# Normed context loops: root, key bias and small SBUF operations moved to GpSimd

**Profiler page.** The page is one execution under the profiler, slowest core; times in us unless marked ns, Lnnn a source line. Parts: engine busy times, 40 slices in busy tenths (PEclk is TensorE's granted clock), DMA queues, the critical chain, the costliest instruction groups (busy, mean ns, idle before and its releaser), DMA issues. The chain is left out here.

```text
span 3398.1 us, 34475 instructions
## 1 busy us (share of the span) xinstructions
PE 2928.2 (86%) x10306; PEld 1460.1 (43%) x10306; DVE 2306.3 (68%) x3705; ACT 1661.5 (49%) x3370; POOL 1177.2 (35%) x992
## 2 busy tenths in 40 slices
PE   7999999999798989999961349898967799999897
PEld 3344444443456654444440123333334344444564
DVE  4688888888265536888737657888876378885243
ACT  2555555555243225666620137676742166665243
POOL 0023333335200003666615004666761046665002
PEclk9999999999999989999985669999978799999998
DMA  2100000000060011110010100000000210100301
GB/s 109 38 0 20 20 20 20 20 0 11 18 177 1 1 71 41 40 40 30 1 64 12 40 10 20 11 11 11 1 18 29 84 51 30 40 30 1 115 1 44
DMA packets 73482, 110.50 MB, mean 33 GB/s; under 512 B 15792, under 2 KB 61776, under 8 KB 71888
## 3 DMA queue, kind: packets, MB, share of 16 engines
q1 hardware_dynamic: 73296, 108.29, 9.9%
HBM read 107.23 MB, written 1.05 MB: 32 GB/s over the span
## 5 line engine op out<-in xcount | busy, mean ns | idle before, releaser
L814 POOL TENSOR_TENSOR acc<-acc,probs 128x512 f32<-128x512 f32 (+2 forms) x768 | 982.3, 1279 | 739.9 <-ACT probs L635 708.5
L532 PE MATMUL psum<-probs,ctx_rows 128*128 128x512 f32 (+1 forms) x1248 | 634.1, 594 | 16.6 <-ACT probs L635 6.8
L515 PE MATMUL psum<-QT,ctxT 128*128 128x512 f32 (+1 forms) x1248 | 634.0, 594 | 3.2 <-PEq L56 1.9
L716 DVE TENSOR_TENSOR probs<-probs,psum 128x512 f32<-128x512 f32 (+2 forms) x832 | 557.7, 675 | 10.4 <-PE psum L556 10.1
L659 ACT COPY probs<-psum 128x512 f32<-128x512 f32 (+2 forms) x624 | 364.7, 585 | 275.4 <-PE psum L515 271.1
L470 PE MATMUL psum<-wk_sb,ctxT 128*128 128x512 f32 (+1 forms) x832 | 388.9, 595 | 11.9 <-ACT ksq L586 10.7
L532 PEld LDWEIGHTS psum<-probs,ctx_rows 128*128 128x128 f32 (+1 forms) x1248 | 234.1, 190 | 320.6 <-issue 283.7
L740 DVE SCALAR_TENSOR_TENSOR top<-psum,hidden,top 128x512 f32<-128x512 f32 (+1 forms) x384 | 287.5, 749 | 121.8 <-ACT probs L659 118.9
L586 ACT ACTIVATE ksq<-psum 128x1024 f32<-128x1024 f32 (+1 forms) x208 | 212.7, 1023 | 281.9 <-PE psum L470 281.0
L811 POOL COPY acc<-probs 128x512 f32<-128x512 f32 x64 | 39.5, 618 | 839.3 <-ACT probs L635 839.3
L635 ACT ACTIVATE probs<-probs,hidden 128x512 f32<-128x512 f32 (+1 forms) x416 | 299.0, 723 | 56.6 <-DVE probs L716 54.6
(11 more groups left out here) (440 smaller groups left out, 3888.7 us busy)
## 6 DMA issues: line engine op xcount, KB each, us to landing
ctx_rows<-in_ctx_rows SPq DMA_DIRECT2D x24, 832.0 KB, 4.6
ctxT<-in_ctx_T SPq DMA_DIRECT2D x24, 800.5 KB, 4.9
ctxT<-in_ctx_T SPq DMA_DIRECT2D x8, 792.5 KB, 4.3
wq_sb<-in_L_xattn_Wq SPq DMA_DIRECT2D x3, 2048.0 KB, 7.6
wo_sb<-in_L_xattn_Wo SPq DMA_DIRECT2D x3, 2048.0 KB, 9.9
wd<-in_L_ffn_wd SPq DMA_DIRECT2D x1, 3072.0 KB, 12.0
w_q<-in_L_attn_w_aq SPq DMA_DIRECT2D x8, 256.0 KB, 3.2
w_o<-in_L_attn_w_ao SPq DMA_DIRECT2D x1, 2048.0 KB, 10.4
```

Source lines behind the costliest of these rows:

```text
L515: nc.tensor.matmul(M.bank[i % BANKS][0:m, :], key, M.QT[:, s, HG * (g % U):HG * (g % U + 1), :], start=True, stop=True).then_inc(S["scored ...
L532: last = nc.tensor.matmul(M.bank[V_BANKS[g % len(V_BANKS)]], rows[0:m, s % 2, t, :], probs[0:m, j % RING, :], start=t == 0, stop=t == NT - 1)
L716: nc.vector.tensor_tensor(x, x, M.bank[M_BANKS[g % len(M_BANKS)]][0:m, :], ALU.subtract).then_inc(S["shifted"], 1)
L814: nc.gpsimd.tensor_tensor(a, a, x, ALU.add).then_inc(S["summed"], 1)
```

**Timings so far.**

| | before |
|---|---|
| time, median of 3 runs | 3398.93 us (3394.53 to 3399.92) |
| profiled execution | 3399.84 us, span 3398.1 us |
| TensorE matmul busy | 2928.2 us, 86% of the span |
| VectorE busy | 2306.3 us, 68% |
| ScalarE busy | 1661.5 us, 49% |
| GpSimd busy | 1177.2 us, 35% |

**Reference program.**

```python
def _ln(t, w, b):
    m = jnp.mean(t, axis=-1, keepdims=True)
    v = jnp.var(t, axis=-1, keepdims=True)
    return (t - m) * jax.lax.rsqrt(v + EPS) * w + b

q = _ln((x @ Wq + bq).reshape(b, s1, H, HD), qn_w, qn_b)          # 8 x 64 x 16 x 16
kv = jnp.concatenate([y_main @ Wk + bk, y_main @ Wv + bv], axis=-1)  # 1585 rows of context
kv = kv.reshape(b, s2, H, 2 * HD)
k = _ln(kv[..., :HD], kn_w, kn_b)
v = kv[..., HD:]
ctx = _attn(qT, k.transpose(0, 2, 1, 3), v.transpose(0, 2, 1, 3))
...
ctx = ctx + DCA_WEIGHT * ctx_dca      # attention to the last 16 rows, done apart
return ctx @ Wo + bo
```

**Change tried.** The Newton step of the inverse root goes from four operations on VectorE to five on GpSimd, in both normed loops. In layer 2 ScalarE alone reads the projected bank: it copies the keys and the values, and GpSimd adds the key bias in SBUF, where VectorE added it on the way out of the bank. Squares, reductions and the logarithm come two steps later, and the root too. For each group of 13 steps, the spreading of the reciprocal sum over heads and the two additions to the output move from VectorE to GpSimd, with semaphores of their own. Cut to its core (three new semaphore names, and lines of context, are left out):

```diff
@@ -479,7 +479,6 @@
                     if t >= 2:
-                        pe.wait_ge(S["keys_biased"], NT * s + t - 1)
                         pe.wait_ge(S["vals_kept"], NT * s + t - 1)
@@ -589,9 +588,11 @@
                     act.wait_ge(S["projected"], NT * s + t + 1)
-                    act.wait_ge(S["keys_biased"], NT * s + t + 1)
                     if t == 0 and s >= 3:
                         act.wait_ge(S["valued"], SPAN * (s - 2))
+                    if t == 0 and s >= 1:
+                        act.wait_ge(S["keys_turned"], len(PAIRS) * s)
+                    nc.scalar.copy(kn[0:m, t, :], M.bank[X_BANK + t % 2][0:m, 0:DIM])
                     nc.scalar.copy(vals[0:m, s % 3, t, :], M.bank[X_BANK + t % 2][0:m, DIM:2 * DIM]).then_inc(S["vals_kept"], 1)
@@ -622,7 +623,7 @@
                             if g >= 2:
-                                act.wait_ge(S["divided"], g - 1)
+                                act.wait_ge(S["joined"], g - 1)
                             nc.scalar.copy(part[:, g % 2, :], M.bank[V_BANKS[g % len(V_BANKS)]][:, 0:P]).then_inc(S["value_kept"], 1)
@@ -633,7 +634,7 @@
                         nc.scalar.activation(x, x, ACT.Exp, bias=bias, scale=scale).then_inc(S["exped"], 1)
-                    s = key_stats(i, 2 if dca else 1)
+                    s = key_stats(i, 4 if dca else 1)
                     if s is not None:
@@ -661,8 +662,8 @@
                         keep_values(*key_tile(i, 1))
-                    if key_tile(i, 1):
-                        square_keys(*key_tile(i, 1))
+                    if key_tile(i, 3):
+                        square_keys(*key_tile(i, 3))
                     if key_pair(i, TURN + 1):
@@ -676,27 +677,11 @@
-                def bias_keys(s, t):
-                    m = tiles[t][1] - tiles[t][0]
-                    dve.wait_ge(S["projected"], NT * s + t + 1)
-                    if t == 0 and s >= 1:
-                        dve.wait_ge(S["keys_turned"], len(PAIRS) * s)
-                    nc.vector.tensor_tensor(kn[0:m, t, :], M.bank[X_BANK + t % 2][0:m, 0:DIM], brow[0:m, :],
-                                            ALU.add).then_inc(S["keys_biased"], 1)
-
                 def reduce_keys(s, t):
                                             AX.X, ALU.add).then_inc(S["reduced"], 1)
-
-                def inverse_root(s):
-                    y, v, x = (z[:, s % SLOTS, :, :] for z in (rk, var, aid))
-                    dve.wait_ge(S["root_ready"], s + 1)
-                    step(nc.vector.tensor_tensor(x, y, y, ALU.mult))
-                    step(nc.vector.scalar_tensor_tensor(x, v, EPS * WIDTH, x, ALU.add, ALU.mult))
-                    step(nc.vector.scalar_tensor_tensor(x, x, -0.5 / WIDTH, y, ALU.mult, ALU.mult))
-                    nc.vector.scalar_tensor_tensor(y, y, 1.5, x, ALU.mult, ALU.add).then_inc(S["scaled"], 1)
@@ -745,13 +730,8 @@
                         reduce_half(*half_of(i - 1))
-                    if key_tile(i, 0):
-                        bias_keys(*key_tile(i, 0))
-                    if key_tile(i, 2):
-                        reduce_keys(*key_tile(i, 2))
-                    s = key_stats(i, 3 if dca else 2)
-                    if s is not None:
-                        inverse_root(s)
+                    if key_tile(i, 4):
+                        reduce_keys(*key_tile(i, 4))
                     turned = M.bank[T_BANK].rearrange("p (b c) -> p b c", b=4)
@@ -761,6 +741,8 @@
                         dve.wait_ge(S["sum_turned"], g + 1)
+                        if dca and g >= 2:
+                            dve.wait_ge(S["rest_ready"], g - 1)
                         nc.vector.tensor_reduce(z, turned, AX.X, ALU.add).then_inc(S["sum_ready"], 1)
@@ -769,10 +751,7 @@
                         if dca:
-                            step(nc.vector.reciprocal(z, z))
-                            nc.vector.tensor_tensor(apart[:, g % 2, :, :], z.unsqueeze(2).broadcast_to([P, 4, 32]),
-                                                    pair[:, :].unsqueeze(1).broadcast_to([P, 4, 32]),
-                                                    ALU.mult).then_inc(S["rest_ready"], 1)
+                            nc.vector.reciprocal(z, z).then_inc(S["inverted"], 1)
                         else:
@@ -780,10 +759,8 @@
                         if dca:
-                            x, o = part[:, g % 2, :], M.OT[:, g % U, g // U * SEQ:(g // U + 1) * SEQ]
-                            step(nc.vector.tensor_tensor(x, x, M.bank[T_BANK][:, 0:P], ALU.mult))
-                            step(nc.vector.tensor_tensor(o, o, x[:, 0:SEQ], ALU.add))
-                            nc.vector.tensor_tensor(o, o, x[:, SEQ:P], ALU.add).then_inc(S["divided"], 1)
+                            x = part[:, g % 2, :]
+                            nc.vector.tensor_tensor(x, x, M.bank[T_BANK][:, 0:P], ALU.mult).then_inc(S["divided"], 1)
                         else:
@@ -791,6 +768,22 @@
             def _(pool):
+                step = Chain(pool, S["pool_step"])
+
+                def inverse_root(s):
+                    y, v, x = (z[:, s % SLOTS, :, :] for z in (rk, var, aid))
+                    pool.wait_ge(S["root_ready"], s + 1)
+                    step(nc.gpsimd.tensor_scalar(x, v, EPS * WIDTH, -0.5 / WIDTH, ALU.add, ALU.mult))
+                    step(nc.gpsimd.tensor_tensor(x, x, y, ALU.mult))
+                    step(nc.gpsimd.tensor_tensor(x, x, y, ALU.mult))
+                    step(nc.gpsimd.tensor_scalar(x, x, 1.5, None, ALU.add))
+                    nc.gpsimd.tensor_tensor(y, y, x, ALU.mult).then_inc(S["scaled"], 1)
+
+                def bias_keys(s, t):
+                    m = tiles[t][1] - tiles[t][0]
+                    pool.wait_ge(S["vals_kept"], NT * s + t + 1)
+                    nc.gpsimd.tensor_tensor(kn[0:m, t, :], kn[0:m, t, :], brow[0:m, :], ALU.add).then_inc(S["keys_biased"], 1)
+
                 def scale_keys(s, n):
@@ -812,8 +805,27 @@
                             nc.gpsimd.tensor_tensor(a, a, x, ALU.add).then_inc(S["summed"], 1)
+                    if key_tile(i, 2):
+                        bias_keys(*key_tile(i, 2))
+                    s = key_stats(i, 5 if dca else 2)
+                    if s is not None:
+                        inverse_root(s)
                     if key_pair(i, TURN - 1):
                         scale_keys(*key_pair(i, TURN - 1))
+                    g = due(i, NT + VAL + 1)
+                    if dca and g is not None:
+                        pool.wait_ge(S["inverted"], g + 1)
+                        if g >= 2:
+                            pool.wait_ge(S["rest_spread"], g - 1)
+                        nc.gpsimd.tensor_tensor(apart[:, g % 2, :, :], rest[:, g % 2, :].unsqueeze(2).broadcast_to([P, 4, 32]),
+                                                pair[:, :].unsqueeze(1).broadcast_to([P, 4, 32]),
+                                                ALU.mult).then_inc(S["rest_ready"], 1)
+                    g = due(i, NT + VAL + 4)
+                    if dca and g is not None:
+                        pool.wait_ge(S["divided"], g + 1)
+                        x, o = part[:, g % 2, :], M.OT[:, g % U, g // U * SEQ:(g // U + 1) * SEQ]
+                        step(nc.gpsimd.tensor_tensor(o, o, x[:, 0:SEQ], ALU.add))
+                        nc.gpsimd.tensor_tensor(o, o, x[:, SEQ:P], ALU.add).then_inc(S["joined"], 1)
```

More of the change, by code:

```diff
@@ L395, in context_columns @@
             tiny = sb("key_eps", [P, 1])
-        with stage(nc, "ready", "scored", "by_act",
+        with stage(nc, "ready", "scored", "by_act", "inverted", "joined", "pool_step",
                    "by_dve", "maxed", "top_turned", "most_ready", "most_spread", "shifted", "exped", "valued", "summed",
```

**Predicted.** TensorE bounds layer 2's loop nearly everywhere, except a wait for VectorE's root once per sequence. Of 6 us there 2.5 come back, leaving 3.5 x 7 = 25 us, less 3 for the fill: 3377 us, range 3350 to 3402.

**After the run.** Run time stayed within half a per cent, down by 0.28%.

The changed kernel takes 3387.6 us against 3397.2 for the kernel before on the same chip, a ratio of 0.9972 with a 95% interval of 0.9964 to 0.9981: faster, by 9.6 us where 22 were forecast. The first line of the page of after, busy times of the whole span, shows the work that moved: VectorE 2306 to 2213 us, GpSimd 1177 to 1314.

The account below looks back on a forecast made before the run.

Parts of the forecast that it names:

- the held root idles TensorE once per sequence, and that 6 us per sequence could go: Layer 2's context loop: transposes wait 4.1 us behind VectorE's root, slowed matmuls add 2; about 6 us per sequence, 43 in all.
- of the 6 us per sequence 2.5 come back through GpSimd's load: Layer 2, each sequence: GpSimd's added work returns 2.5 of the 6 us, leaving 3.5 x 7 = 25 us.
- a later first turn: Layer 2, each sequence: the first turn of keys must wait for GpSimd's root and first scalings, an estimated 2 us.
- slower turns: Behind the first turn GpSimd needs 2.5 us per step against TensorE's 1.79: 4 us over six steps, partly paid already.
- GpSimd's root: Five operations of 208 elements on GpSimd, at most 0.51 us each, scaled from 0.625 us for 256; root 2.5 us.
- The count of 7: Layer 2: 28.7 us of waits in 7 occurrences, so the 3.5 us gain per sequence is taken 7 times, 25 us.
- The fill: Start of layer 2's loop: with the key bias on GpSimd it costs 3 us.
- Layer 0: The root in layer 0 has steps to spare, so moving it there changes nothing.
- VectorE had time for the small operations per group: Layer 2: the small operations per group leave VectorE, which had time for them beside TensorE; no gain was put on them.
- The key bias, priced at the fill alone: Bias moved to GpSimd: a cost of 3 us in the fill; its 13 biases (8 us) per sequence count in the rival.
- The rival, a kernel slower by 14 us through GpSimd's load: GpSimd, with 13 biases and root, falls behind and idles TensorE 8 us per sequence, not 6: 3412 us; slower 0.10.
- The ring of scores: In the rival, GpSimd falling behind holds up ScalarE's ring of scores and the turns; TensorE idles 8 us per sequence.

**Why the prediction was right in its sign and wrong in its size.**

The forecast was 3377 us, 22 us less than before. Measured was 9.6 us less. The main cause is that GpSimd, which took over the work, became the limit of the stretch that it was to relieve: in the changed kernel it runs without a visible pause for 18 us, from the first operation of the root to the last scaling of the keys. TensorE waits 3.06 us for the first scalings and needs 13.7 us or more for the turns (the transposes of the keys, with the scores and products between them), which took 12.1 us before. Without the Newton step in that stretch the changed kernel took 3354.3 us, 33 us less; with the same work begun one step earlier it took 3390.3 us, no less; with TensorE's idle time filled by matmuls, so that its clock stayed up, it took 3384.7 us and the turns were no shorter.

- **That the held root idles TensorE once per sequence, and that 6 us per sequence could go, was right.** With everything left on VectorE, but one input of each of these operations in PSUM and the root behind the group's maximum, the wait of TensorE fell from 28.7 to 2.7 us in the loop, a sequence from 61.7 to 55.7 us, and the kernel took 3357.3 us.
- **The term of the sum that failed: of the 6 us per sequence 2.5 come back through GpSimd's load.** It was 3.7: a sequence gained 2.3 us, not 3.5. By the forecast, 2 us of this were a later first turn and 0.5 were left for slower turns. From the last projection to the first turn the time did fall by the forecast 4 us (16.4 to 12.3), but the turns grew from 12.1 to 13.8 us, and in two of six sequences to 14.9. The two parts hid errors against each other: the wait before the first turn is 3.06 us, not 2, and the slowed matmuls that were to go with the idle time mostly moved into the turns. Yet it is GpSimd that sets the turns: in a sequence of the changed kernel in which the granted clock stayed at 1.00, TensorE waited 0.50 and 0.88 us for scalings, and the turns took 13.75 us all the same.
- **GpSimd's root was put too low.** It was to take 2.5 us at most, by scaling a longer operation's time to 208 elements; it took 3.38 us, since an operation with two inputs took 0.62 to 0.63 us, as long as the scaling of 256 elements, and each operation waits for the one before.
- **The count of 7 was wrong.** The gain was taken times 7, from a total wait of 28.7 us in 7 occurrences; these were six of 4.7 us and one of 0.8. In the first sequence of the loop there was nothing of the kind to win: GpSimd stood idle while VectorE took the root there, and its operations took 0.36 to 0.38 us each. That sequence became 2.9 us longer. TensorE waits 4.7 us in all up to its first turn, 4.11 of it for the first scalings, where it waited 3.4 us before, and then goes on at a granted clock of 0.50 at first, where before the clock stayed up.
- **The end of the loop was left out.** GpSimd's sums come in last there. In the kernel before, the last product ends at 2517.07 us and TensorE waits 6.09 us for the last sum; in the changed kernel it waits 9.43 us, and the loop ends 3.7 us later behind its last product. From the last product to the loop's last operation are 13.8 us instead of 10.1. With the small operations per group alone on GpSimd they are 13.8 us as well, with the root alone on GpSimd 10.1, so the loss goes with those operations. Timeline of the end of the loop, the kernel before:

```profile
2510.50 12.61 POOL L814 TENSOR_TENSOR acc<-acc,probs 128x512 f32<-128x512 f32 x9
...
2523.16 1.12 PE L565 MATMUL psum<-ident,acc 128*128 128x128 f32 x4 [6.09 <-POOL acc L814]
```

The same of the changed kernel:

```profile
2502.70 11.09 POOL L807 TENSOR_TENSOR acc<-acc,probs 128x512 f32<-128x512 f32 x8
...
2513.84 1.11 PE L564 MATMUL psum<-ident,acc 128*128 128x128 f32 x4 [9.43 <-POOL acc L807]
```

- **The fill (the first projections, before the first sequence) was to cost 3 us and was 1.5 us shorter;** that may be luck. In its first 3.5 us the trace before has a granted clock of 0.54 and that of the changed kernel 1.00; with the changed kernel's work begun one step earlier the clock fell there again, and the fill took 31.0 us, no less than the 30.1 of before. Layer 0 gave nothing, as forecast.
- **That VectorE had time for the small operations per group (the spreading of the reciprocal sum, two additions) held only for the kernel before.** With the root alone moved, the kernel took 3406.2 us, slower than before: a spreading of 128 elements with both inputs in SBUF lasted 6.9 us while GpSimd ran on. With one input in PSUM it took 0.29 us, and the kernel 3374.8 us. Moving these operations alone changed nothing (3395.0 us). So this part of the change gains nothing by itself, but without it the root's part loses.
- **The key bias, priced at the fill alone, costs more.** With it back on VectorE, and its steps as early as before, the rest of the change took 3377.9 us instead of 3387.6. That this is the 3377 us forecast for the whole change is chance.
- **The rival, a kernel slower by 14 us through GpSimd's load, had the right mechanism in the turns** and did not come to that size: GpSimd was busy 89% of the loop (275 of 310 us), and the loss it caused stayed below the gain. The ring of scores, which it named too, was held up once, for 4.4 us.

The sum by landmarks: six sequences at -2.3 us (-14.0), the first +2.9, the fill -1.5, the end +3.7, together -8.9; 1.9 us of the 10.8 between the two profiled spans lie behind the loop, where the code is the same; the same stretch took 864 to 870 us in the other runs, so this is within its spread. Put as a way from the forecast 22 us to about 11: six sequences fell 7.2 us short of their 3.5 each and the first one 6.4, the end costs 3.7, and the fill and the rest give back 4.5 and 1.9.

**What to carry to other kernels.**

A slow operation can be slow for where its operands lie. Before work is moved off VectorE because it takes four times as long there as its size warrants, look at what GpSimd does at that moment, put one input in PSUM, and see which results stand behind it in VectorE's order: the kernel that did both moved nothing to GpSimd and took 3357.3 us against 3387.6. The input in PSUM without the later place gave 3391.5 us; the later place alone was not tried. When work is moved to an engine that runs in order, add up everything it has between the wait that starts it and the result that is wanted, and test the parts of a change both alone and together: here the root, the key bias and the operations per group each gained or lost time depending on where the others were.

**What the runs showed of the hardware.**

- An operation of VectorE with two inputs in SBUF waited for GpSimd as long as that ran on: 128 elements in 6.89 to 6.91 us six times and 3.25 us on average, against 0.29 us with one input in PSUM; 208 elements in 1.47 us, against 0.38 us for the same operation while GpSimd stood idle and 0.36 to 0.38 us for such operations with one input in PSUM. This agrees with the Trainium skill, "SBUF — State Buffer", section "Who interferes with whom", by which such an instruction contends with a GpSimd instruction that reads SBUF. What these runs add is the length: between two sums, as in the kernel before, the operation of VectorE got in after one GpSimd instruction (1.47 us), but in the row of sums and scalings it was held through nine of them.
- After idle times of 2.2 us (behind a shorter one of 0.5) TensorE went on at a granted clock of 0.50, the 1.2 GHz level, for about 9 us. An idle time of 3.06 to 3.07 us was followed by turns at a mean clock of 1.00, 0.88 and 0.80 in three sequences of one run, so its length alone did not decide. Three matmuls per sequence in that idle time kept the clock up, and the score behind them at 1.02 instead of 1.91 us.
- GpSimd's time was not in proportion to the number of elements: with two full inputs 512 took 1.27 us, 256 took 0.73 (the bias) and 208 took 0.63. An estimate from these: 0.2 us per operation and 2.1 ns per element. The scaling of 256, whose second input is one value for each 16 elements, took 0.62. An operation of 208 elements with one input and one scalar took 0.73 us where one with two scalars took 0.36.
